# Softmax of two cross attentions: division moved from the probabilities to a block's result

### What does this kernel compute?

```python
q = split_heads(queries @ Wq + bq)
k = split_heads(keys @ Wk + bk)
v = split_heads(values @ Wv + bv)
scores = jnp.einsum('bhqd,bhkd->bhqk', q, k) / jnp.sqrt(jnp.float32(HD))
scores = jnp.where(mask, jnp.float32(-1000000000000000.0), scores)
attn = jax.nn.softmax(scores, axis=-1)
ctx = jnp.einsum('bhqk,bhkd->bhqd', attn, v)
ctx = ctx.transpose(0, 2, 1, 3).reshape(b, sq, d)
return ctx @ Wo + bo
```

### Which lines change?

The exponentials are turned as they are, undivided, and are kept with the four heads innermost ([P, L, HG]), so a head's columns are 4 floats apart; there are five such buffers in place of three, and GpSimd's products and their four buffers are gone. The 16 columns that stood beside each head's values and held zeros now hold ones (the tail mask in the tail), so the value products give each row sum 16 times. SyncE stores these to RS beside the values to AT. For each half of a block VectorE inverts RS and multiplies AT by it (`divide`), ahead of the output product. The lags are one unit shorter.

```diff
@@ -1299,8 +1299,10 @@
                     def _(dve):
                         step = Steps()
                         nc.vector.tensor_scalar(par[:, :], parity[:, :], scale, None, ALU.mult)
-                        nc.vector.memset(VM[:, :, :, HD:2 * HD], 0.0)
-                        nc.vector.memset(VT[:, :, :, HD:2 * HD], 0.0).then_inc(dve_step, 1)
+                        nc.vector.memset(VM[:, :, :, HD:2 * HD], 1.0)
+                        for b in range(B):
+                            ins = nc.vector.tensor_copy(VT[:, b, :, HD:2 * HD], tailmask[:, :, 0:HD])
+                        ins.then_inc(dve_step, 1)
                         dve.wait_ge(dve_step, at(dve_step, step.next()))
                         dve.wait_ge(bias_copied, at(bias_copied, 1))
                         for ch in range(KD):
@@ -1361,18 +1363,17 @@
 
             n_sets = NT // HG * NG
             n_units = n_sets * HG
-            EX = [tmp(f"EX{i}", [P, HG, L]) for i in range(3)]
-            PN = [tmp(f"PN{i}", [P, HG * L]) for i in range(4)]
+            EX = [tmp(f"EX{i}", [P, L, HG]) for i in range(5)]
+            RS = tmp("RS", [P, KD, 512])
             PT = [tmp(f"PT{i}", [P, HG, 512]) for i in range(2)]
             PTT = [tmp(f"PTT{i}", [TR, 512]) for i in range(2)]
             SB = [tmp(f"SB{i}", [P, 512]) for i in range(2)]
             nm = tmp("nm", [P, n_units, 2, 2])
-            sm = tmp("sm", [P, n_units, HG])
-            rc = tmp("rc", [P, n_units, HG])
             AT = XT
-            per = 16 * HG
+            per = 16 * HG * 2
+            per_out = HG * NG
             W_AFTER = 9
-            TURN_LAG, SUM_LAG = 3, 5
+            TURN_LAG, SUM_LAG = 2, 4
 
             def place(n):
                 m, quad, i = n // (HG * NG), n // HG % NG, n % HG
@@ -1419,7 +1420,7 @@
 
                     def turn(n):
                         m, quad, i, b, c = place(n)
-                        pe.wait_ge(normed, at(normed, n + 1))
+                        pe.wait_ge(probs, at(probs, n + 1))
                         if n >= 2:
                             before = n - 2
                             if before % HG == HG - 1:
@@ -1429,8 +1430,8 @@
                         if n >= HG and i == 0:
                             pe.wait_ge(tails_copied, at(tails_copied, n // HG))
                         for g in range(HG):
-                            nc.tensor.transpose(ps[:, 4 + n % 2, g * P:(g + 1) * P], PN[n % 4][:, g * P:(g + 1) * P], ident[:, :])
-                        nc.tensor.transpose(ps[0:TR, 6, i * P:(i + 1) * P], PN[n % 4][:, HG * P:HG * L], ident[:, :]).then_inc(turned, 1)
+                            nc.tensor.transpose(ps[:, 4 + n % 2, g * P:(g + 1) * P], EX[n % 5][:, 0:P, g], ident[:, :])
+                        nc.tensor.transpose(ps[0:TR, 6, i * P:(i + 1) * P], EX[n % 5][:, P:L, :].rearrange("p l g -> p (l g)"), ident[:, :]).then_inc(turned, 1)
 
                     def sums(t, last):
                         m, quad, i, b, c = place(HG * t)
@@ -1450,8 +1451,7 @@
 
                     def results(k, m):
                         free_ring(k)
-                        for j in range(2):
-                            pe.wait_ge(heads_stored[j], at(heads_stored[j], per * (NG // 2) * (m + 1)))
+                        pe.wait_ge(normed, at(normed, KD * (m + 1)))
                         for i in range(HG):
                             c = HG * m + i
                             for kk in range(KD):
@@ -1484,9 +1484,13 @@
                         nc.vector.tensor_reduce(nm[:, n], ps[:, ring(k):ring(k) + 2, 0:2 * L].rearrange("p j (e l) -> p j e l", e=2),
                                                 AX_X, ALU.max, negate=True).then_inc(max_ready, 1)
 
-                    def reciprocals(n):
-                        dve.wait_ge(probs, at(probs, n + 1))
-                        nc.vector.reciprocal(rc[:, n, :], sm[:, n, :]).then_inc(recip_made, 1)
+                    def divide(m, kk):
+                        for j in range(2):
+                            dve.wait_ge(heads_stored[j], at(heads_stored[j], per * (KD * m + kk + 1)))
+                        nc.vector.reciprocal(RS[:, kk, :], RS[:, kk, :]).then_inc(recip_made, 1)
+                        dve.wait_ge(recip_made, at(recip_made, KD * m + kk + 1))
+                        cols = slice(512 * m, 512 * (m + 1))
+                        nc.vector.tensor_tensor(AT[:, kk, cols], AT[:, kk, cols], RS[:, kk, :], ALU.mult).then_inc(normed, 1)
 
                     def copy(n):
                         t, i = divmod(n, HG)
@@ -1513,22 +1517,24 @@
                         elif kind == "none":
                             done += 1
                         else:
+                            if n == NT // HG - 1:
+                                divide(n, 1)
                             add(k, n)
                             continue
                         if 0 <= done - TURN_LAG < n_units:
                             copy(done - TURN_LAG)
-                        if 1 <= done <= n_units:
-                            reciprocals(done - 1)
+                        if done >= per_out and done % per_out in (0, W_AFTER - 2):
+                            divide(done // per_out - 1, int(done % per_out > 0))
 
                 @block.scalar
                 def _(act):
                     def exponentials(k, n):
                         act.wait_ge(max_ready, at(max_ready, n + 1))
-                        if n >= 3:
-                            act.wait_ge(normed, at(normed, n - 2))
+                        if n >= 5:
+                            act.wait_ge(turned, at(turned, n - 4))
                         for g in range(HG):
-                            ins = nc.scalar.activation(EX[n % 3][:, g, :], ps[:, ring(k) + g // 2, g % 2 * L:(g % 2 + 1) * L], ACT.Exp,
-                                                       bias=nm[:, n, g // 2, g % 2:g % 2 + 1], accum_out=sm[:, n, g:g + 1])
+                            ins = nc.scalar.activation(EX[n % 5][:, :, g], ps[:, ring(k) + g // 2, g % 2 * L:(g % 2 + 1) * L], ACT.Exp,
+                                                       bias=nm[:, n, g // 2, g % 2:g % 2 + 1])
                         ins.then_inc(probs, 1)
 
                     def copy_rest(t):
@@ -1560,26 +1566,18 @@
                         if i == HG - 1 and 0 <= t < n_sets:
                             copy_sums(t)
 
-                @block.gpsimd
-                def _(pool):
-                    for n in range(n_units):
-                        pool.wait_ge(recip_made, at(recip_made, n + 1))
-                        if n >= 4:
-                            pool.wait_ge(turned, at(turned, n - 3))
-                        nc.gpsimd.tensor_tensor(PN[n % 4][:, 0:HG * P].rearrange("p (g l) -> p g l", g=HG), EX[n % 3][:, :, 0:P],
-                                                rc[:, n, :].unsqueeze(2).broadcast_to([P, HG, P]), ALU.mult)
-                        nc.gpsimd.tensor_tensor(PN[n % 4][:, HG * P:HG * L].rearrange("p (l g) -> p g l", g=HG), EX[n % 3][:, :, P:L],
-                                                rc[:, n, :].unsqueeze(2).broadcast_to([P, HG, TAIL]), ALU.mult).then_inc(normed, 1)
-
                 @block.sync
                 def _(sp):
                     for t in range(n_sets):
                         m, quad, i, b, c = place(HG * t)
                         sp.wait_ge(sums_copied, at(sums_copied, t + 1))
+                        if m >= 1:
+                            sp.wait_ge(normed, at(normed, KD * (m - 1) + quad // 2 + 1))
                         for g in range(HG):
                             rows_ = slice(64 * (quad % 2) + HD * g, 64 * (quad % 2) + HD * (g + 1))
+                            sp.dma_start(RS[rows_, quad // 2, :], SB[t % 2][32 * g + HD:32 * (g + 1), :]).then_inc(heads_stored[t % 2], 16)
                             sp.dma_start(AT[rows_, quad // 2, 512 * m:512 * (m + 1)], SB[t % 2][32 * g:32 * g + HD, :]).then_inc(heads_stored[t % 2], 16)
-            advance((scores_made, n_units), (max_ready, n_units), (probs, n_units), (recip_made, n_units), (normed, n_units), (turned, n_units),
+            advance((scores_made, n_units), (max_ready, n_units), (probs, n_units), (recip_made, KD * n_sets // NG), (normed, KD * n_sets // NG), (turned, n_units),
                     (turned_copied, (HG - 1) * n_sets), (rest_copied, n_sets), (tails_copied, n_sets), (pv, n_sets), (sums_copied, n_sets),
                     *((s_, per * n_sets // 2) for s_ in heads_stored[0:2]), (y_out, NT // 2), (x_used, NT))
```

### Where does the old version spend its time?

How to read it: one execution, slowest core, us unless ns; L and a number is a source line. 1 busy time by engine, 2 the same in 40 slices (tenths; PEclk the granted TensorE clock), 3 DMA queues, 4 the chain that set the end, 5 groups by cost and what they waited for, 6 DMA issues and landing times. The chain is left out here.

```text
span 2644.7 us, 39140 instructions
## 1 busy us (share of the span) xinstructions
PE 1937.1 (73%) x12493; PEld 1393.8 (53%) x12493; DVE 1143.6 (43%) x3226; ACT 815.8 (31%) x2452; POOL 744.5 (28%) x1401
## 2 busy tenths in 40 slices
PE   4985799967998589998627650004799966997796
PEld 3324799954444435554527620004699963444696
DVE  3465111124564487775561259825211123564111
ACT  2531111101565227776101031131111112673131
POOL 0120122211453003444003347641122211552121
PEclk8986899987799789999759975555799986898698
DMA  4012899951000142221208621102799960001695
GB/s 152 24 40 81 285 332 326 326 187 37 7 13 15 35 119 57 59 59 37 80 2 283 240 53 32 23 6 80 264 337 327 326 203 23 11 14 50 218 344 197
DMA packets 246764, 350.59 MB, mean 133 GB/s; under 512 B 35063, under 2 KB 198296, under 8 KB 245813
## 3 DMA queue, kind: packets, MB, share of 16 engines
q1 hardware_dynamic: 227509, 311.25, 35.9%
q0 software_dynamic: 18784, 36.08, 4.0%
q10 hardware_dynamic: 320, 1.44, 0.4%
HBM read 290.25 MB, written 47.22 MB: 128 GB/s over the span
## 5 line engine op out<-in xcount | busy, mean ns | idle before, releaser
L1071 PEld LDWEIGHTS banks<-e_xt,w 128*128 128x128 f32 x3488 | 415.3, 195 | 6.7 <-issue 0.8
L1071 PE MATMUL banks<-e_xt,w 128*128 128x128 f32 x3488 | 416.0, 278 | 0.5 <-DMA w<-in_L_ffn_w_dram 0.5
L1084 PE MATMUL banks<-w,XN 128*128 128x256 f32 x1744 | 396.1, 379 | 0.0
L1084 PEld LDWEIGHTS banks<-w,XN 128*128 128x128 f32 x1744 | 322.2, 190 | 39.1
L1123 ACT ACTIVATE XN<-banks 128x512 f32<-128x512 f32 x180 | 107.5, 597 | 654.4 <-PE banks L1071 654.4
L1044 POOL DMA_INDIRECT expert_results<-XN,dest x121 | 119.6, 988 | 587.2 <-DVE XN L1162 480.3
L1040 POOL DMA_INDIRECT XN<-expert_rows,source x121 | 117.7, 972 | 386.6 <-POOLq L767 217.6
L1914 DVE TENSOR_REDUCE s_part_max<-banks 128x1 f32<-128x512 f32 (+1 forms) x320 | 189.5, 633 | 58.6 <-PE banks L1848 58.1
L1149 DVE COPY e_xt<-banks 128x128 f32<-128x128 f32 x194 | 47.3, 286 | 350.6 <-PE banks L1062 350.6
L1945 ACT ACTIVATE s_PT<-banks 128x512 f32<-128x512 f32 (+3 forms) x384 | 172.9, 492 | 70.0 <-PE banks L1872 62.8
L2344 PE MATMUL banks<-t_CRP,XT 128*128 128x256 bf16 x48 | 9.6, 329 | 221.4 <-DVE XT L2429 221.4
(11 more groups left out here) (426 smaller groups left out, 3532.0 us busy)
## 6 DMA issues: line engine op xcount, KB each, us to landing
w<-in_L_ffn_w_dram SPq DMA_DIRECT2D x156, 1024.0 KB, 7.2
w<-in_L_ffn_W_dram SPq DMA_DIRECT2D x38, 1024.0 KB, 8.5
w<-in_L_ffn_w_dram SPq DMA_DIRECT2D x48, 512.0 KB, 4.5
expert_rows<-XN SPq DMA_DIRECT2D x5, 2048.0 KB, 7.6
XN<-expert_results SPq DMA_DIRECT2D x16, 512.0 KB, 6.4
XT<-expert_results SPq DMA_DIRECT2D x12, 512.0 KB, 8.3
s_QS<-q_parts SPq DMA_DIRECT2D x96, 64.0 KB, 2.7
s_KS<-k_parts SPq DMA_DIRECT2D x96, 64.0 KB, 2.8
```

The lines of the kernel that those rows point to most:

```text
L1071: ins = nc.tensor.matmul(ps[:, H_OUT + par * 2 + f // 4, f % 4 * P:(f % 4 + 1) * P], w1[:, u, k, f * P:(f + 1) * P], xt[:, par, k, :], sta ...
L1084: ins = nc.tensor.matmul(ps[:, Y_OUT[par], 0:D], hT[:, par, f, :], w2[:, u, f, :], start=(f == 0), stop=(f == fc - 1))
```

### How long did it take before?

| | |
|---|---|
| time, median of 3 runs | 2645.94 us (2644.48 to 2648.96) |
| profiled execution | 2646.48 us, span 2644.7 us |
| busy: PE, DVE, ACT, POOL | 1937.1, 1143.6, 815.8, 744.5 us |
| maxima (L1484) in attention1, first to last start | 673.2 to 834.9 us |
| maxima (L1484) in attention3, first to last start | 2240.0 to 2401.7 us |
| products of GpSimd (L1569), each attention | x64, 1041 ns each |
| exponentials (L1530), each attention | x256, 395 and 396 ns each |

### What did the forecast say?

TensorE's own order of work was taken to bound both attentions. Each stage loses 22.5 us at divisions in the loop plus 7 at the end, less 5 from the shorter chain: 24.5, two stages 49, giving 2696 us, range 2668 to 2742.

### What happened to the run time?

Slower: a run takes 3.0% more time than it did.

The changed kernel took 2725.73 us (median of 4 runs, 2724.03 to 2729.68) beside 2647.45 us for the kernel before on the same chips: ratio 1.0298, 95% interval 1.0281 to 1.0316. It is 78.3 us slower, within the range of 2668 to 2742 and 30 us over the forecast of 2696.

A forecast was written before the change was run, and what follows sets the result against it.

The forecast's parts named there:

- TensorE bounds the loop, and busy time taken off the other engines returns nothing: Both changed attentions: TensorE busy 39.36 of 40 us at full clock; other engines' slack makes their removed work return nearly nothing.
- A RECIPROCAL costs 3.34 us and its product 0.69: First attention's 128x512 times, 3344 and 692 ns, taken to mean each division blocks VectorE about 4.2 us with waits.
- A first division of a block costs TensorE 3 us: In the loop, the next maximum stands behind the division and TensorE has little more than one unit's work: 3 us lost.
- the upper end of its range: Whole kernel, up to 2742 us: covers a lower granted clock after stalls and transposes slowed by strided weight reads.
- A second division costs 4.5 us, since it also waits for the last stores: Per block: eight issues take 6 us, landing some 2.5 us after VectorE comes to the wait; 4.5 us lost.
- The shorter chain gives back 0.08 us a unit, 10 us in all: From maximum to probabilities, closing the small waits left: about 0.08 us a unit, 5 us a stage, two stages.
- the stride: Transposes read weights at a stride of 16 bytes; unpriced, time higher if it slows them.
- The end of each attention grows by 7 us: Stage end: stores add 3 us, last division 4.2, the one before some 2; GpSimd's step and lag give back 2.
- The strongest other side, divisions that fit into VectorE's idle time: Divisions fit VectorE's idle 15 us in 40, scores unheld; shorter chain gives 5 us a stage: 2636 us; chance of faster 0.06.

### Why was the prediction right in direction and 30 us short?

The measured cause: the eight long reciprocals of each attention stand ahead of maxima on VectorE, TensorE runs dry behind them, and its granted clock then drops to half for 3 to 10 us. With the reciprocals alone left out the kernel took 2659.03 us in place of 2725.73, so 66.7 of the 78.3 us hang on them; with all of them kept, but each cut into quarters between the maxima, and the second ones and the output product put later, it took 2667.02 us, so it is their length and place, not their work. Against the kernel without reciprocals, TensorE's idle time in the loops makes 27.7 us of the loss and its slower matmuls 31.7 us.

- *TensorE bounds the loop, and busy time taken off the other engines returns nothing.* Right. GpSimd's products went away altogether (66.6 us of busy time in each attention) and that gave no time back. With the reciprocals left out the loops ran at the old pace, 256 matmuls in 40 us.
- *A RECIPROCAL costs 3.34 us and its product 0.69.* Right: 3348 and 692 ns, read from the first attention, where the same shapes occur.
- *A first division of a block costs TensorE 3 us.* This step failed, by size. The stretches of eight units that hold the six first divisions within the loops lost 34.4 us, 5.7 for each division, forecast 18. The stall itself was somewhat below the forecast: TensorE idled 2.3 us behind each. The rest is the term that the sum lacked: its matmuls took 20.0 us more in these stretches than in the same ones without reciprocals, 3.3 us for each division, with the granted clock at 0.50 behind each gap (four matmuls of the scores took 1.40 us instead of 0.79). With each head's exponentials kept contiguous, the clock stayed up behind two such divisions, and there one cost 2.5 us. The prediction had the clock only in the upper end of its range.
- *A second division costs 4.5 us, since it also waits for the last stores.* The total was near (25.5 us for six, 4.2 each, forecast 27), by luck, as its parts were not. The wait for the stores to land was 0.6 to 1.3 us, not 2.5, as eight issues took 4.9 us and not 6. In its place stood again the clock: the matmuls took 11.7 us more, TensorE idled 13.8 us. Without the stores of the sums these stretches gave back 16.9 us, 2.8 for each, as the gap ahead of the output product shrank from 1.9 to 2.5 us to 1.2 us and the clock stayed up behind it (5.41 us for the product at the lower clock, 3.72 within the loop before the change). What was left was 1.4 us each, (140.7 - 132.1) / 6.
- *The shorter chain gives back 0.08 us a unit, 10 us in all.* Failed. Four units in a row with neither a division nor an output product among them, a quiet set, took 9.24 us before and 9.28 after. The small waits did close, but each unit's transposes now load weights at a stride of 16 bytes, 210 ns in place of 140, which made a unit that waits for nothing 1.77 us in place of 1.68. With the heads kept contiguous a quiet set took 8.90 us: the gain was there, and the layout took it. So the forecast's 10 us did not come back. The prediction had named the stride and left it unpriced. The Trainium skill, "Advanced Engine Details and Errata", section "SBUF Cachelines", says that SBUF has lines of 16 bytes and that accesses which go to another line each time pay a penalty; the trace agrees, with 210 against 142 ns for the load and 1.42 against 1.23 us for four exponentials that write so.
- *The end of each attention grows by 7 us.* Right: 7.0 and 7.7 us. Eight stores landed 6.4 us after the copy, four had taken 3.9, and the last division put 4.1 us more before the output product.
- *The strongest other side, divisions that fit into VectorE's idle time.* Its condition was met only when they were cut: with four quarters in place of each division, and the second ones and the output product put later, TensorE did not wait in the loop. Even then the ends kept the kernel at 2667.02 us, above the kernel before.

The account, from the profiled executions: idle time of TensorE in the loops 27.7 us (13.9 at first divisions, 13.8 at second ones), slower matmuls 31.7 us (20.0 and 11.7), the ends 14.7 us, and the start of the two loops 4.3 us (from the first row maximum of an attention to its sixteenth 84.7 us for both, before 80.4; with reciprocals added to the old kernel it was 82.4, so part of it varies from run to run). That is 78.4 of 80.4 us. The clock can't be set by itself, so its share is read from the traces and not shown by a run of its own; its shortfall from 1.00 over the same stretches, 32.0 us, agrees with the slower matmuls.

The 30 us between forecast and result are, by the same terms: about 15 us more at the divisions within the loops (59.9, forecast 45), 10 us of gain that did not come, 4 us at the start of the loops, and 1 us at the ends.

### What carries over to other kernels?

Price an operation moved off a common path by its longest uninterrupted piece on the engine that feeds the bottleneck, not by the sum of work: sixteen divisions of 4.1 us cost 67 us here, and the 48 quarters of 1.2 us that stood in the loops in their place cost about 1 us there. Count, too, what work the waiting engine has in hand when the piece starts: a reciprocal of the same shape cost 0.7 to 1.0 us in the old order, where TensorE had 4.8 us of it. Where the bottleneck is TensorE at full clock, add to each idle gap the chance of a slow stretch behind it; in the changed kernel the slow stretches cost somewhat more than the gaps. When a reduction is put off to the end of a block, look at what the block's last result then waits for: transfers and the division there are bare time.

### What did the runs show of the hardware?

- In the kernel after the change TensorE's granted clock fell to 0.50 behind all twelve gaps in its loops, which were 1.9 to 2.5 us long, and stayed there for 3 to 10 us. With each head's exponentials kept contiguous it stayed at 1.00 behind two of six gaps of 2.43 us, and was down for 21 us behind another. It did not fall behind the six gaps of 0.85 us that added reciprocals made in the kernel before, nor behind the six of 1.18 us with the stores of the sums left out. But with the divisions in quarters it fell at two of six places behind a pair of shorter gaps, 0.94 and 0.58 us in one and 0.82 and 0.58 us in the other, so the length of one gap doesn't settle it.
- A 3.32 us block on VectorE cost TensorE 0.7 to 1.0 us in the order of work before the change, and a 4.07 us block 4.0 to 7.0 us in the order after it, where the lags are one unit shorter and TensorE had 1.6 us less work in hand.
- A weight load of 128x128 in float32 took 142 ns from contiguous columns and 210 ns at a stride of 16 bytes; written at that stride, four exponentials of 128x154 took 1.42 us against 1.23 us.
